# Attention probabilities turned by one transposing transfer per unit instead of by TensorE

**Trace summary.** One profiled execution on the slowest core, in us unless ns is written; L12 is line 12 of the kernel. 1 busy time (PEld: TensorE's weight loads), 2 busy tenths in 40 slices (PEclk: granted clock), 3 DMA queues, 4 the chain that ended last, 5 costly groups with the idle time before them and its releaser, 6 DMA issues.

```text
span 3630.9 us, 57890 instructions; the slowest of 8 cores (3628.1 to 3630.9 us)
## 1 busy us (share of the span) xinstructions
PE 3557.7 (98%) x19160; PEld 1741.6 (48%) x19456; DVE 1827.1 (50%) x3201; ACT 870.7 (24%) x2357; POOL 475.5 (13%) x813
## 2 busy tenths in 40 slices
PE   5999999999999999999999999999999999999998
PEld 3544444445554455554455554455554444444443
DVE  4633333567777677776667776677550111101111
ACT  3422222233333223332233332233220000000000
POOL 2322221110010101001110010110001111001110
PEclk8999999999999999999999999999999999999999
DMA  7544423454554654545554454554418544844441
GB/s 199 104 74 86 84 59 71 77 99 89 96 97 89 105 102 94 95 90 104 105 98 89 91 102 91 102 108 79 98 40 271 152 128 132 256 146 139 128 139 47
DMA packets 207027, 395.13 MB, mean 109 GB/s; under 512 B 84496, under 2 KB 141968, under 8 KB 190352
## 3 DMA queue, kind: packets, MB, share of 16 engines
q0 software_dynamic: 42112, 163.60, 27.0%
q1 hardware_dynamic: 164624, 227.80, 22.3%
HBM read 395.53 MB, written 109.05 MB: 139 GB/s over the span
## 4 chain that ended last, share of the span: by engine, by line
PE 97%; DMA 1%; issue 1%; DVE 0%; ACT 0%; POOL 0%; SPq 0%; DVEq 0%; POOLq 0%; ACTq 0%
PE PBIG L932 94%; PE PBIG L937 3%; DMA xtr<-x 1%; DMA wR<-wk 0%; PE PBIG L1014 0%; DVE ST L612 0%; ACT xnb L828 0%; POOL ST L476 0%; ACT sqj L844 0%; DVE gf L816 0%; DVE xr L818 0%; DVE tB L636 0%; POOL wR L465 0%; ACT gf L927 0%; DVE ST L616 0%
## 5 line engine op out<-in xcount | busy, mean ns | idle before, releaser
L932 PE MATMUL PBIG<-xnT,w3T 128*128 128x512 bf16 x4057 | 922.9, 379 | 2.1
L932 PE MATMUL PBIG<-xnT,w1T 128*128 128x512 bf16 x3907 | 895.8, 379 | 9.7
L932 PEld LDWEIGHTS PBIG<-xnT,w3T 128*128 128x128 bf16 x4096 | 397.6, 98 | 468.5
L932 PEld LDWEIGHTS PBIG<-xnT,w1T 128*128 128x128 bf16 x4096 | 389.7, 98 | 423.3
L932 PE MATMUL PBIG<-wR,xnT 128*128 128x512 bf16 x2504 | 554.0, 381 | 3.3 <-issue 0.4
L869 ACT ACTIVATE p_bf<-PBIG,ST 128x1152 bf16<-128x1152 f32 (+8 forms) x256 | 250.9, 980 | 947.1 <-DVE ST L731 947.0
L816 DVE TENSOR_TENSOR gf<-gf,sl 128x512 f32<-128x512 f32 x64 | 44.3, 692 | 787.3 <-ACT gf L927 787.3
L932 PEld LDWEIGHTS PBIG<-wR,xnT 128*128 128x128 bf16 x2560 | 250.6, 98 | 300.8 <-issue 4.9
L806 DVE TENSOR_TENSOR hidb<-t,PBIG 128x512 bf16<-128x512 f32 x256 | 176.1, 688 | 317.1 <-PE PBIG L932 313.2
L731 DVE TENSOR_REDUCE ST<-PBIG 128x1 f32<-128x1152 f32 (+8 forms) x256 | 270.8, 1058 | 26.7 <-DVE PBIG L727 0.7
L884 ACT ACTIVATE w2x<-PBIG 128x512 bf16<-128x512 f32 x256 | 152.2, 595 | 354.2 <-PE PBIG L932 348.7
(11 more groups left out here) (75 smaller groups left out, 2921.9 us busy)
## 6 DMA issues: line engine op xcount, KB each, us to landing
w1T<-w POOLq DMA_DIRECT2D x64, 512.0 KB, 6.1
w3T<-w POOLq DMA_DIRECT2D x64, 512.0 KB, 7.7
w2x<-w POOLq DMA_DIRECT2D x32, 1024.0 KB, 10.1
hid_scr<-hidb SPq DMA_DIRECT2D x128, 256.0 KB, 6.2
w2pp<-w2x SPq DMA_DIRECT2D x128, 256.0 KB, 3.2
ring<-w2pp SPq DMA_DIRECT2D x32, 1024.0 KB, 6.4
ringv<-w2pp SPq DMA_DIRECT2D x32, 1024.0 KB, 6.3
hpx<-hid_scr SPq DMA_DIRECT2D x8, 2048.0 KB, 16.3
```

Source lines behind the costliest of these rows:

```text
L932: return e.matmul(o, l, r, start=s, stop=st, skip_group_check=True)
```

**Timings so far.**

- median of 3 runs: 3632.77 us (3632.61 to 3633.08)
- profiled execution: 3632.53 us, span 3630.9 us on its slowest core
- TensorE (PE) matmul busy: 3557.7 us, 98% of the span
- VectorE (DVE) / ScalarE (ACT) / GpSimd (POOL) busy: 50% / 24% / 13%
- chain that ended last: PE 97%, DMA 1%, issue 1%
- DMA: GpSimd's queue q0 / hardware queue q1, share of 16 engines: 27.0% / 22.3%
- granted TensorE clock, by core: 0.995 to 0.996

**Task.**

```python
xn = layernorm(x)
q, k, v = xn @ Wq, xn @ Wk, xn @ Wv
q, k = rope(rmsnorm(q)) * log_pos, rope(rmsnorm(k))
p = softmax(mask(q @ k.T / sqrt(128)))          # 16 heads, causal, window 1024
s = rmsnorm((p @ v) * silu(xn @ Wg)) * gn_weight
hidden = fwht(silu(xn @ W1.T) * (xn @ W3.T))
out = x + s * silu(hidden @ W2.T)
```

**Change tried.** The transposes of the probabilities, their PSUM target and VectorE's two copies are gone. SyncE issues one transposing transfer per unit, from `p_bf` to `pTs`, once the exponentials are written; in slot n it is that of unit n+1. The values product waits for the transfer's semaphore, and so does the exponential that fills the same `p_bf` buffer two units later.

```diff
+            def turn_probs(u):
+                e.wait_ge(a_exp, u.n + 1)
+                if u.n == 1:
+                    for p in range(4):
+                        e.wait_ge(d_gst[p], 16 * GK * NT // 4)
+                if u.n >= 2:
+                    e.wait_ge(p_pv, u.n - 1)
+                e.dma_start(heads(pTs[u.n % 2][:, 0:u.win]),
+                            p_bf[u.n % 2][:, 0:u.win],
+                            transpose=True).then_inc(d_pT[u.n % 2], 16)
+
+            turn_probs(UNITS[0])
             for n in range(NS):
                 if n % 4 == 1 and 3 <= m + 2 < GK * NT:
                     load_qg(m + 2)
...
                             store_w2(k, j // 2)
+                if n + 1 < NS:
+                    turn_probs(UNITS[n + 1])
                 if n % 2 == 1:
                     store_hidden(n)
...
-                evict_pT(u)
...
-                if u.wt == 9:
-                    evict_pB(u)
...
             def exps(u):
...
-                    e.wait_ge(p_pT, u.n - 1)
-                    if NINE[u.n - 1] > 0:
-                        e.wait_ge(p_pB, NINE[u.n - 1])
+                    e.wait_ge(d_pT[u.n % 2], 16 * (u.n // 2))
...
             def values(u):
-                e.wait_ge(v_pT, u.n + 1)
-                if u.wt == 9:
-                    e.wait_ge(v_pB, NINE[u.n + 1])
+                e.wait_ge(d_pT[u.n % 2], 16 * (u.n // 2 + 1))
...
-                e.wait_ge(a_exp, n + 1)
                 if n + 1 < NS:
                     scores(UNITS[n + 1])
-                prob_T(u)
...
-                if u.wt == 9:
-                    prob_T9(u)
```

More of the change, by code:

```diff
@@ L78, in __init__ @@
         self.win = 128 * self.wt
-        self.na = min(self.wt, 8)
 UNITS = [Unit(n) for n in range(NS)]
-NINE = [0]
-for _u in UNITS:
-    NINE.append(NINE[-1] + (_u.wt == 9))
 def bfly_of(slot):
@@ L256, in build_program @@
         d_ql, d_gl = sems("d_ql", 3), sems("d_gl", 3)
-        d_s = sems("d_s", 2)
+        d_s, d_pT = sems("d_s", 2), sems("d_pT", 2)
         d_w1, d_w3 = sems("d_w1", 3), sems("d_w3", 3)
@@ L273, in build_program @@
             sem, ("v_ab", "v_y", "v_kq", "p_kqT", "v_kqT"))
-        p_s, v_mk, v_mx, a_exp, v_rl, p_pT, v_pT, p_pB, v_pB, p_pv = map(
-            sem, ("p_s", "v_mk", "v_mx", "a_exp", "v_rl", "p_pT", "v_pT", "p_pB",
-                  "v_pB", "p_pv"))
+        p_s, v_mk, v_mx, a_exp, v_rl, p_pv = map(
+            sem, ("p_s", "v_mk", "v_mx", "a_exp", "v_rl", "p_pv"))
         v_w, a_gs, g_rv, g_rw, v_fin = map(
@@ L738, in recip @@
                 e.reciprocal(smx(u, 2), smx(u, 1)).then_inc(v_rl, 1)
[L740 to L750, removed]
             def gate(u):
```

**After the run.** The edit saved 1.7% of the run time.

| | before | after |
|---|---|---|
| runs, us | 3632.35 to 3633.08, median 3632.69 | 3560.32, 3566.83, 3589.08, 3670.02, median 3577.95 |
| profiled execution / its span | 3632.53 / 3630.9 | 3589.08 / 3587.5 |
| TensorE matmul busy | 3557.7 us | 3487.9 us |
| VectorE busy | 1827.1 us | 1682.0 us |

The ratio of after to before is 0.9834, with a 95% interval of 0.9808 to 0.9859: faster by 1.4 to 1.9%.

What follows compares the result with a forecast made beforehand. TensorE was taken to bound the kernel: removing 97 us of transposes gives about 3,536 us with a free transfer, and about 14 us of late transfers brings it to 3,550 us, 8 times in 10 between 3,530 and 3,650.

Steps and rivals of the forecast that it cites:

- TensorE bounds the stage, so its transposes are worth their full length, 97 us.: On TensorE, busy almost without a gap: removing 1,728 transposes of about 0.056 us each saves 97 us.
- a free transfer: Whole kernel with the transposes gone and the transposing transfer costing nothing: about 3,536 us.
- Some 12 us are left for a transfer.: Nine-block slot: from the exponential's end to its unit's values product, some 12 us for one transfer of 288 KB.
- A nine-block turn takes 4.3 us of the engines, by the share of the q load.: Transfer engines: about 1.9 us for each 128 KB q load, hence 4.3 us for a nine-block transfer.
- The q load's remainder: Queue's 338 us of engine time, less 229 us for its other 78 MB at 340 GB/s: about 1.9 us per load.
- The engines come close to full in wide slots, which costs about 14 us.: Wide slots of 8.3 us, engines already 51% in use: late transfers give back about 14 us.
- The rival, 4,230 us, in which each turn holds its queue at the q load's pace.: 128 wide slots grow from 8.8 to 13.7 us, about 4,230 us; chance of slower by over 0.2%: 0.22.

**Why the prediction was right, and where its sum was off.**

The main cause of the measured outcome: TensorE lost 97 us of transposes, and the slowest core gave some 40 us of that back, because a few of the 256 turns (the transposing transfers) ran beside GpSimd's weight loads and landed too late. Either load taken away removes most of it. With the W2 loads cut to 64 columns, and nothing else changed, the kernel took 3544.7 to 3547.4 us and each core waited for just one turn. With the W1 and W3 loads cut and W2 whole, the waits for turns fell from 122.1 us over the eight cores to 15.0.

- **TensorE bounds the stage, so its transposes are worth their full length, 97 us.** Right. Core 3 took 3630.7 us before and 3538.7 after, 4.8 of them waits for turns: 96.8 us. With the W1 and W3 loads cut, cores that hardly waited took 3530.6 to 3535.4 us, where the prediction had 3,536 for a free transfer.
- **Some 12 us are left for a transfer.** Nearly right: some 11, since the slots are shorter now. The turn issued at 1048.64 us landed 19.0 us later; TensorE's weight loads had ended at 1059.30, 10.7 us after the issue, and the values product began 8.55 us after that.
- **A nine-block turn takes 4.3 us of the engines, by the share of the q load.** Mis-sized: 1.9 us by the rise of the queue's share. The q load's remainder had been worked out by taking all other stores at the best speed seen, which charged their slowness to it: its own 256-byte packets in the trace of the kernel before took 0.7 us of the 16 engines for each load, not 1.9. The Trainium skill, "Advanced Engine Details and Errata", section "X-Bar Transpose (TRN2)", says "TRN2 transpose DMAs are as fast as regular DMAs". The trace agrees only in part. A turn of at most 288 KB landed in 4.1 us at the median, a W2 store of 256 KB in 3.3; but the queue's 84.9 MB before took 338 us of the engines, and the 52.3 MB that the turns added took as long again.
- **The engines come close to full in wide slots, which costs about 14 us.** Late transfers came, as forecast, but this is the step that failed in size and place. On average the engines were 68% busy, not full, and the give-back was three times as large: 3578 less 3534 is 44 us. It was not spread over the wide slots but came in 7 stalls on the slowest core, six of them beside a W2 load. There the engines were full by the same measure: over one turn of 19.0 us the packets' time was 101.5% of theirs, at 101 GB/s, where the stage's mean was 123 GB/s at 68%. An average share does not see this.
- **One time for eight cores.** The prediction had no term for it. The cores' waits ranged from 4.5 to 41.5 us in one execution. Their mean span, 3554.4 us, is near the predicted 3,550, but by luck, since the 14 us of late transfers held neither these stalls nor the clock; the slowest, 3587.5, sets the time. Core 1 was the slowest in one run and core 6 in two others, which fits that runs that repeated within 0.02% before now spread from 3560 to 3589.
- **The lower clock after a stall.** No term either: the clock stood at half for some 3 us of work after a wait of 8.1 us, and 10 us of the slowest core's time are left when its waits are taken off, of which the lower clock after its five long stalls makes up about 9.4.
- **The rival, 4,230 us, in which each turn holds its queue at the q load's pace.** Did not happen: 4.1 us at the median, not 13.7.

What stays open is how the loads slow a turn. The size of the rows is not all of it: with each W2 load as two back-to-back transfers of half the row, the waits were still 80.8 us over the eight cores and the time 3559 to 3571. With the halves in two successive slots the waits were 74.6 us and the time 3556 to 3565. The unchanged kernel waited 122.1 us in one execution and 143.7 in another, and took 3563 to 3577 beside the latter; with one profile of each variant, neither a gain from smaller rows nor one from spreading is shown. No run tells whether a turn merely lacks engine time or its packets are held up in some other way: during a late one the packets' time filled the engines, and they moved less than usual. Nor is it shown why the same loads delay turns on one core and not on another: core 4 waited once, core 1 seven times. The turn at slot 244, 4.7 to 7.6 us late on every core when W2 was cut, stands behind 4 MB of loads in its own queue, but that is not enough: with the W1 and W3 loads cut and the 4 MB unchanged it cost 0.4 us or less. Moving the 4 MB was not tried.

**What to carry to other kernels.**

When work moves from a saturated engine to a transfer, cost the transfer twice: its typical landing against the slack, and its landing beside the largest load that can be in flight with it. The first tells the gain, the second what is given back. If the metric is the slowest of several cores, a rare stall counts at its worst draw among them, and the clock that falls during the stall adds to it.

**What the runs showed of the hardware.**

Two transfers on different queues can slow each other to less than what the engines usually move. Beside a W2 load the turn, 4.1 us at the median, took 19 to 22 us, and the W2 load of the first such case 17.6 us where the median is 9.7:

```profile
DMA  0039997668596998496956831399513125899919
...
q1 hardware_dynamic: 2151, 0.86, 60.2%
q0 software_dynamic: 144, 1.05, 41.3%
...
w2x<-w POOLq DMA_DIRECT2D x1, 1024.0 KB, 17.6
hid_scr<-hidb SPq DMA_DIRECT2D x1, 256.0 KB, 15.0
```

This is the DMA view of the slowest core of the changed kernel, 1048.6 to 1067.7 us. The two shares add up to 101.5% of the engines, at 101 GB/s. The digits are the share in 40 slices, in tenths; each packet counts where it starts, so a digit of 1 to 3 does not mean that the engines were free. A plain store behind the turn in its queue was late as well: 15.0 us, where its median is 6.4.
